# Three of eight shared-expert groups move from before the routed blocks to behind them, in a cross-attention and mixture-of-experts layer

## The chip, the cores and the metric

One core of a Trainium2 chip runs the kernel. The metric is the device time of one execution in microseconds (us), taken as the median of several runs.

## The reference

For 8 batches of 512 rows of 256 numbers (4096 tokens):

```
x = x + tanh(g_xattn) * cross_attention(layernorm(x), ctx)
h = layernorm(x)
tidx, tw = route(h)                       # 8 of 64 experts for each token
routed = sum over the 8: tw * (relu(h @ up[e])**2 @ down[e])
shared = relu(h @ shared_up)**2 @ shared_down      # 256 -> 512 -> 256, every token
out = x + tanh(g_ffn) * (routed + shared)
```

Everything is float32.

## The kernel before, in words

The attention stage takes the first 1900 us or so. It also routes the tokens, batch by batch: each token's normalised row is scattered to DRAM (`rows_in_blocks`), so that the rows of one expert lie in blocks of 128. The change is in the two stages behind it, each a block of its own (all engines meet between them). A *group* is a batch of 512 tokens, four tiles of 128.

**finish_routing** (lines 1316 to 1639) routes the last batch and computes the shared experts of all eight groups.

- POOL scatters the rows of the last two batches, 64 indirect DMAs in a row (L1419).
- PE works group by group: `turn` transposes the four normalised tiles (8 matmuls, L1445), `ups` makes the hidden rows (16 matmuls, L1458), `downs` multiplies back (32 matmuls, L1474). ACT copies the transposes and makes relu (L1504) and square (L1508).
- DVE normalises group after group into a ring of three buffers (L1541), adds the shared result to x (two additions of 512 columns a group, L1549), makes the block table (L1570 on), and calls `order`: three operations a tile (L1565, L1567, L1568) that bring a token's eight gates into the order of its slots (`gate8`). Here it does so for the second sixteen of 32 tiles.
- SP loads the shared weights and all `up` weights (L1393); then it waits until the last scatter has landed, loads four chunks of the `down` weights (L1379; a chunk is four experts, 512 KB), then the rows of the first eight blocks in four loads of 256 KB (L1406), and once the last group is transposed three more chunks.

**experts** (lines 1647 on) runs 320 blocks of 128 rows. Blocks 0 to 63 are the first block of each expert; blocks 64 to 319 are what overflows, 32 for each batch, their experts read from a table. Each engine has its program written out, with semaphores between them.

- For block i PE transposes the rows (L1807), multiplies block i-2 by its up weights (L1780) and block i-4 by its down weights (L1800).
- ACT copies the transposes (L1757), the up weights of the table's expert from block 64 on (L1752), and the even results (L1738); up to block 63 also relu (L1763).
- DVE squares (L1858), copies the odd results (L1832), from block 64 on also makes relu (L1854). One `order` operation (L1840, L1843, L1845) runs in each of the first 48 blocks, for the first sixteen tiles. From block 112 on one `combine` follows each block (L1825): x of a tile gains a gate times one gathered result, one of 256 in all.
- SP loads rows two blocks at a time (L1696), eight ahead, the remaining nine `down` chunks (L1716) in between, stores results four blocks at a time (L1703), and stores finished batches (L1708).
- POOL gathers the results of a tile's rows, 256 indirect DMAs of 128 rows of 1 KB (L1883). It starts when `ordered` has counted 48; a batch's first gathers wait for the stores of its blocks; gather n waits for combine n-8, as there are eight landing places.

SBUF is full: the gates and slots that `order` reads lie where the landing places and the result buffer `y` come to be.

Of the kernel before, what the change touches and what calls it, by code (L numbers as in the profile page):

```python
# [6 lines left out]
ALU = mybir.AluOpType  # L7
# [134 lines left out]
MORE = 4096  # L142
LATER = T_T // 2


# [423 lines left out]
def setup(nc, pers, rope, router, ins, wqk_dram, wv_dram):  # L569

    with ExitStack() as ctx:
# [18 lines left out]
        rope_loaded, rope_repeated, rope_turned = sem("rope_loaded"), sem("rope_repeated"), sem("rope_turned")  # L590
        norms, rows_loaded = Norms(nc, pers, sem, "first_"), sem("rows_loaded")

        def parts(part, n, c):
# [37 lines left out]
        def _(act):  # L631
            loads = sem("small_loads")
            act.dma_start(natural[:, 0], ins["cos"].rearrange("(t p) d -> p t d", p=P)).then_inc(rope_loaded, 16)
# [681 lines left out]

def finish_routing(nc, pers, ins, kept, router, up, down, xs_dram, table_dram, slots_dram, gates_dram):

    with ExitStack() as ctx:
# [37 lines left out]
        total = sb([P, T_T])  # L1356
        cells = sb([P, 2, TOP_K, E_R])
        whole = sb([P, E_R], mybir.dt.int32)
# [14 lines left out]
        gates_ready = sem("gates_ready")  # L1373
        all_loaded, last_kept = sem("all_loaded"), sem("last_kept")
        router.gathered()

# [8 lines left out]
        def _(sp):  # L1385
# [52 lines left out]
        def _(pe):  # L1438
# [23 lines left out]
            def downs(g):  # L1462
                n = g * E_S
                if g + 1 < N_G:
# [19 lines left out]
            router.rank(pe, last, ps_l[:])  # L1484
            for g in range(1, N_G):
                ups(g)
                downs(g)

        @block.scalar
        def _(act):  # L1490
# [19 lines left out]
            copies(0)  # L1510
            for g in range(N_G):
# [5 lines left out]
                if g + 1 < N_G:  # L1517
                    copies(g + 1)
                if g == 0:
                    router.keep_ranks(act, last, ps_l[:])  # L1520
                if g == 2:
                    router.keep_last(act, last_kept)

        @block.vector
        def _(dve):
# [35 lines left out]

            def order(tiles):
                for t in tiles:
                    c = cells[:, t % 2]
                    done(dve.tensor_tensor(c, router.of_tile(router.slot_all, t).unsqueeze(1).broadcast_to([P, TOP_K, E_R]),  # L1565
                                           kept.key[:, t].unsqueeze(2).broadcast_to([P, TOP_K, E_R]), ALU.is_equal))
                    done(dve.tensor_tensor(c, c, router.of_tile(router.gate_all, t).unsqueeze(1).broadcast_to([P, TOP_K, E_R]), ALU.mult))  # L1567
                    done(dve.tensor_reduce(kept.gate8[:, t], c, mybir.AxisListType.X, ALU.add))  # L1568

            def table():  # L1570
                dve.wait_ge(made, 4)
                held, named = cells[:, 0], cells[:, 1]
                for q in range(PACK):
# [73 lines left out]
def experts(nc, pers, ins, out, kept, router, up, down, xs_dram, y_dram):  # L1647

    with ExitStack() as ctx:  # L1649
# [8 lines left out]
        land = kept.more_part(0, TOP_K, D)  # L1658
        y = kept.more_part(TOP_K * D, YR, D)
        x_t = pers.x_nat[:, XR:XR + 4]  # L1660
        act_r = kept.part(2, P)
# [12 lines left out]
        y_in = [sem(f"y_in_{k}") for k in range(TOP_K)]  # L1674
        added, out_stored, ordered = sem("added"), sem("out_stored"), sem("ordered")

        def batch_of(i):
# [14 lines left out]
        def _(sp):  # L1692
# [7 lines left out]
            def store(i):  # L1700
                for parity in range(2):
                    sp.wait_ge(s_y[parity], (i + YC) // 2)
                sp.dma_start(four_blocks(y_dram, i),  # L1703
                             y[:, i % YR:i % YR + YC]).then_inc(y_stored[i % YR // YC], 16)

            def finish(b):
                sp.wait_ge(added, (b + 1) * BODY)
                sp.dma_start(out[b].rearrange("(t p) c -> p t c", p=P), pers.x1[:, b * GT:(b + 1) * GT]  # L1708
                             ).then_inc(out_stored, 16)

            for i in range(0, BLOCKS, XC):
                if i >= XR:
                    load(i)
                e = (i // XC + RING_END) * CHUNK
                if e < E_R:
                    sp.dma_start(down[:, e:e + CHUNK], ins["down_w"][e:e + CHUNK].rearrange("e p n -> p e n")  # L1716
                                 ).then_inc(down_loaded[e // CHUNK], 16)
                if i % YC == 0 and i >= 3 * YC:
                    store(i - 3 * YC)
                b = batch_of(i)  # L1720
                if b is not None and b >= 2 and (i - E_R) % BODY == LAG + 12:
                    finish(b - 2)
            for i in range(BLOCKS - 3 * YC, BLOCKS, YC):
                store(i)
            finish(B - 2)
            finish(B - 1)
            sp.wait_ge(out_stored, 16 * B)

        @block.scalar
        def _(act):  # L1730
# [3 lines left out]
            def keep(i):  # L1734
                act.wait_ge(s_dn, i + 1)
                if i >= YR:
                    act.wait_ge(y_stored[i % YR // YC], i // YR * 16)
                act.activation(y[:, i % YR], ps_y[:, i % 4, 0:D], ACT.Copy).then_inc(s_y[0], 1)  # L1738

# [24 lines left out]
            keep(BLOCKS - 4)  # L1764
            keep(BLOCKS - 2)

        @block.tensor
        def _(pe):
# [44 lines left out]
            for i in range(BLOCKS, BLOCKS + 4):  # L1813
                if i - 2 < BLOCKS:
                    project(i - 2)
                back(i - 4)

        @block.vector
        def _(dve):
# [8 lines left out]
            def keep(i):  # L1828
                dve.wait_ge(s_dn, i + 1)
                if i >= YR:  # L1830
                    dve.wait_ge(y_stored[i % YR // YC], i // YR * 16)
                dve.tensor_copy(y[:, i % YR], ps_y[:, i % 4, 0:D]).then_inc(s_y[1], 1)  # L1832

            def order(n):
                t, part = n // 3, n % 3
                each = [P, TOP_K, E_R]
# [11 lines left out]
            for i in range(BLOCKS):  # L1848
# [17 lines left out]
            for q in range(BODY - LAG, BODY):  # L1866
                combine(q, B - 2)
            for q in range(BODY):
                combine(q, B - 1)

        @block.gpsimd
        def _(pool):
# [12 lines left out]

            pool.wait_ge(ordered, 3 * LATER)
            for b in range(B):
# [11 lines left out]
def program(nc, ins, out):  # L1899
# [5 lines left out]
    slots_dram = nc.dram_tensor("slots_of_groups", [N_G - 1, P, GT * E_R], F32, kind="Internal").ap()  # L1905
    gates_dram = nc.dram_tensor("gates_of_groups", [N_G - 1, P, GT * E_R], F32, kind="Internal").ap()
    with ExitStack() as ctx:
        pers = Persistent(nc, ctx)
# [8 lines left out]
        down = ctx.enter_context(nc.sbuf_tensor("down_all", [P, E_R, D], F32))  # L1917
        finish_routing(nc, pers, ins, kept, router, up, down, xs_dram, table_dram, slots_dram, gates_dram)
        experts(nc, pers, ins, out, kept, router, up, down, xs_dram, y_dram)

# [16 lines left out]
```

## Time and profile before

| | us |
|---|---|
| runs shown | 2499.35, 2501.02, 2506.37 |
| median | 2501.02 |
| span of the profiled execution | 2497.7 |
| own time of the profiled execution | not listed among the three |
| finish_routing, from its first load to the first load of experts | 1906.0 to 2046.3 |
| experts, to the last PE matmul | 2046.3 to 2436.7 |
| gathers and combines behind the last matmul | 2436.7 to 2494.3 |

All times of day below are us from the start of the span. A row of a timeline reads: start, duration, engine, line, operation, output and inputs, count, and in brackets how long the engine was idle before it and what ended that.

### The profile page before, as it was taken

The numbers are of one execution on the slowest core, as the hardware profiler recorded it, in microseconds if no ns is written. First come the engines' busy times: TensorE is split into PE (matmuls) and PEld (weight loads), VectorE is DVE, ScalarE is ACT, GpSimd is POOL, SyncE is SP. The second block draws the span as 40 slices with busy tenths as digits, with TensorE's granted clock in tenths as the row PEclk, the third lists the DMA queues.
The fourth block names the chain that finished last, engine by engine and source line by source line (L and its number), as shares of the span: only waits on it lengthen the run. The fifth ranks groups of instructions, "written<-read, shape, count | busy, mean of one in ns | idle before, by whom it ended". The sixth has DMA issues, their size and how long they took to land. (4 is left out here: it accounts for less than half of the span.)

```text
span 2497.7 us, 40655 instructions
## 1 busy us (share of the span) xinstructions
PE 2279.6 (91%) x11366; PEld 1272.1 (51%) x11366; DVE 2022.6 (81%) x3507; ACT 1541.5 (62%) x2620; POOL 1733.2 (69%) x1515
## 2 busy tenths in 40 slices
PE   3999999999999999999999999999997989999990
PEld 2444445444444444454444444444443668987770
DVE  4778787988988898888889888988896757788883
ACT  4667666756676666667666766665662337766660
POOL 2777685588868886877798688868874700277776
PEclk9999999999999999999999999999998999999995
DMA  9533443111211111111111121111114447799994
GB/s 343 192 127 123 144 154 123 39 62 47 73 48 60 43 60 62 64 60 52 58 47 60 46 74 47 60 48 62 51 52 158 160 150 259 262 327 316 331 321 131
DMA packets 163057, 305.76 MB, mean 122 GB/s; under 512 B 19763, under 2 KB 99059, under 8 KB 160115
## 3 DMA queue, kind: packets, MB, share of 16 engines
q1 hardware_dynamic: 134706, 235.40, 27.6%
q0 software_dynamic: 24576, 67.14, 8.2%
q8 instruction: 105, 1.72, 0.3%
q14 instruction: 150, 1.22, 0.2%
q10 hardware_dynamic: 3520, 0.27, 0.1%
HBM read 172.99 MB, written 129.76 MB: 121 GB/s over the span
## 5 line engine op out<-in xcount | busy, mean ns | idle before, releaser
L1140 POOL TENSOR_SCALAR e<-e 128x1024 f32<-128x1024 f32 x512 | 707.7, 1382 | 319.2 <-ACT e L1048 265.9
L1048 ACT ACTIVATE e<-scores 128x1024 f32<-128x1024 f32 x512 | 525.0, 1025 | 425.9 <-PE scores L904 382.2
L1288 DVE TENSOR_TENSOR e_sum<-e_sum,e 128x1024 f32<-128x1024 f32 x384 | 590.6, 1538 | 100.6 <-POOL e L1140 100.3
L969 PE MATMUL ps_o<-e,v 128*64 128x512 f32 x2048 | 558.8, 624 | 7.9 <-POOL e L1140 7.9
L904 PE MATMUL scores<-q_t,k_t 64*128 64x512 f32 x3072 | 503.7, 433 | 15.5 <-issue 9.7
L904 PEld LDWEIGHTS scores<-q_t,k_t 64*128 64x128 f32 x3072 | 253.2, 188 | 376.4 <-issue 288.2
L1883 POOL DMA_INDIRECT more<-results_in_blocks,index x256 | 246.7, 964 | 247.3 <-DMA results_in_blocks<-more 165.5
L1066 ACT ACTIVATE k_sw<-ps_k 32x512 f32<-32x512 f32 x512 | 301.7, 589 | 53.9 <-PE ps_k L945 48.5
L1120 POOL DMA_INDIRECT rows_in_blocks<-room,r_index_now x192 | 257.4, 1340 | 48.9 <-issue 47.9
L1132 POOL TENSOR_TENSOR k_c<-k_c,k_sw 128x512 f32<-128x512 f32 x128 | 192.6, 1505 | 46.7 <-DVE k_sw L1273 43.9
L945 PE MATMUL ps_k<-ctx_t,wqk 128*128 128x512 f32 x768 | 215.2, 416 | 1.0 <-DVE ctx_t L1164 0.3
L930 PE MATMUL ps_v<-wv,ctx_t 128*128 128x512 f32 x768 | 212.7, 412 | 2.4 <-ACT v L1059 2.4
L969 PEld LDWEIGHTS ps_o<-e,v 128*64 128x64 f32 x2048 | 102.1, 135 | 190.5 <-issue 157.5
L1800 PE MATMUL ps_out<-down_all,room 128*128 (+1 forms) x640 | 194.0, 385 | 2.3 <-DVE room L1858 1.4
L930 PEld LDWEIGHTS ps_v<-wv,ctx_t 128*128 128x128 f32 x768 | 134.8, 188 | 72.2 <-issue 45.5
L945 PEld LDWEIGHTS ps_k<-ctx_t,wqk 128*128 128x128 f32 x768 | 137.3, 192 | 65.9 <-issue 39.2
L1825 DVE SCALAR_TENSOR_TENSOR x<-more,gate,x 128x256 f32<-128x256 f32 x256 | 123.1, 481 | 50.7 <-DMA more<-results_in_blocks,index 49.5
L1780 PE MATMUL ps_hid<-x_nat,room 128*128 128x128 f32 x1024 | 157.4, 276 | 1.3 <-DVE room L1854 1.2
L1005 PE MATMUL ps_y<-wo,o_n 128*128 128x256 f32 x512 | 148.3, 413 | 11.2 <-DVE x L1211 7.6
L1278 DVE TENSOR_TENSOR k_t<-k_c,k_t 128x512 fp32r<-128x512 f32 x128 | 122.6, 958 | 42.8 <-ACT k_t L1074 42.7
L1005 PEld LDWEIGHTS ps_y<-wo,o_n 128*128 128x128 f32 x512 | 89.3, 195 | 127.7 <-issue 110.3
L1757 ACT ACTIVATE x_nat<-ps_x 128x256 f32<-128x256 f32 x320 | 121.2, 379 | 49.3 <-PE ps_x L1807 45.3
(286 smaller groups left out, 3498.6 us busy)
## 6 DMA issues: line engine op xcount, KB each, us to landing
rows_in_blocks<-room SPq DMA_DIRECT2D x16, 2560.0 KB, 10.7
x_nat<-rows_in_blocks SPq DMA_DIRECT2D x160, 256.0 KB, 5.1
results_in_blocks<-more SPq DMA_DIRECT2D x80, 512.0 KB, 4.1
wqk<-wqk_pairs SPq DMA_DIRECT2D x65, 512.0 KB, 3.5
wv<-wv_quads SPq DMA_DIRECT2D x17, 1024.0 KB, 4.8
x_nat<-in_ctx SPq DMA_DIRECT2D x9, 1024.0 KB, 7.8
wo<-in_L_xattn_Wo SPq DMA_DIRECT2D x66, 128.0 KB, 3.3
down_all<-in_L_ffn_down_w SPq DMA_DIRECT2D x16, 512.0 KB, 6.1
```

The costliest lines, as they stand in the source:

```text
L904: mm = pe.matmul(scores[:, c % 2, hh * N:(hh + 1) * N], k_t[rows, att, kp, c * P:(c + 1) * P], q_t[rows, att, qp, :], start=(part == 0), s ...
L930: mm = pe.matmul(ps_v[:], ctx_t[:, a, cc, tile * P:(tile + 1) * P], wv[:, bb, cc], start=(k == 0), stop=(k == 5))
L945: mm = pe.matmul(ps_k[:], wqk[:, jj, bb, cc, 1], ctx_t[:, a, cc, half * N:(half + 1) * N], start=(k == 0), stop=(k == 5))
L969: mm = pe.matmul(ps_o[hh * DH:(hh + 1) * DH, :], v[:, tile, buf, hh * DH:(hh + 1) * DH], e[:, tile % 4, hh * N:(hh + 1) * N], start=(tile ...
L1005: mm = pe.matmul(ps_y[:, i, :], o_n[:, t * P:(t + 1) * P], wo[:, jj], start=True, stop=True)
L1048: act.activation(e[:, c % 4], scores[:, c % 2], ACT.Exp, scale=SCALE).then_inc(s_exp, 1)
L1066: st = act.activation(k_sw[to], ps_k[of], ACT.Copy)
L1120: pool.indirect_dma_start(xs_dram, bass.IndirectOffsetOnAxis(ap=router.index_now[:, t, k:k + 1], axis=0), router.rows[:, t], None).then_in ...
L1140: pool.tensor_scalar(e[:, c % 4], e[:, c % 4], EXP_HI, EXP_LO, ALU.min, ALU.max).then_inc(s_clip, 1)
L1288: dve.tensor_tensor(total, e[:, 0] if c == 2 else total, e[:, tile % 4], ALU.add).then_inc(s_sum, 1)
L1800: pe.matmul(ps_y[:, i % 4, 0:D], act_g[:, i % 4], w, start=True, stop=True).then_inc(s_dn, 1)
L1883: pool.indirect_dma_start(land[:, k], None, y_dram[0:blocks_of(b, k) * P, :], bass.IndirectOffsetOnAxis(ap=at, axis=0)).then_inc(y_in[k], 16)
```

## The change

The shared experts of groups 5, 6 and 7 leave finish_routing. Their rows are still normalised there, and stored to DRAM (`late_rows`). Behind the last routed block the rows and the shared weights are loaded into the room of the `up` weights, and PE, ACT and DVE compute the three groups; DVE adds them to x after combines 7, 19 and 31 of the last batch. All 96 `order` operations go into the first 88 blocks, the second sixteen tiles first. That holds `y` and the landing places for longer: the first 40 blocks keep their results in the room of the last eight `down` experts (`y_early`), and those two chunks are loaded at block 50, once the stores have emptied it.

```diff
+EARLY_G = 5
+LATE_G = N_G - EARLY_G
+SHARED_AFTER = (7, 19, BODY - 1)
+Y_MOVES = 40
...
 # finish_routing, SP
             sp.dma_start(kept.table[:], table_dram.rearrange("(a n) -> a n", a=1)).then_inc(table_in, 16)
+            for g in range(EARLY_G, N_G):
+                sp.wait_ge(x_normed, g + 1)
+                sp.dma_start(late_dram[g - EARLY_G], x_nat[:, g % RING].rearrange("p t n -> p (t n)")).then_inc(late_stored, 16)
             for k in range(GT):
                 sp.wait_ge(router.scattered[k], 16 * TOP_K * N_G)
...
-            sp.wait_ge(x_turned, N_G * C2)
+            sp.wait_ge(x_turned, EARLY_G * C2)
+            sp.wait_ge(late_stored, 16 * LATE_G)
             load_down(sp, range(ROUTING_END, RING_END))
...
 # finish_routing, PE and ACT: loops over range(N_G) become range(EARLY_G)
 # finish_routing, DVE
             normalise(3)
             shared(1)
+            normalise(4)
             table()
-            normalise(4)
+            normalise(5)
             shared(2)
-            normalise(5)
-            order(range(LATER, LATER + 3))
-            shared(3)
+            normalise(6)
             dve.wait_ge(last_kept, 1)
             scale_gates(slice(last * GT, N_G * GT))
             dve.wait_ge(gates_ready, 3)
-            normalise(6)
-            order(range(LATER + 3, LATER + 6))
+            shared(3)
+            normalise(7)
             shared(4)
-            normalise(7)
-            order(range(LATER + 6, LATER + 9))
-            shared(5)
-            order(range(LATER + 9, LATER + 13))
-            shared(6)
-            order(range(LATER + 13, T_T))
-            shared(7)
...
 # experts
+        def y_of(i, n=1):
+            home = y_early if i < Y_MOVES else y
+            return home[:, i % YR:i % YR + n]
+
+        def orders(i):
+            if i < YR:
+                return range(2 * i, 2 * i + 2)
+            return range(i + YR, i + YR + 1) if i + YR < 3 * T_T else range(0)
...
 # experts, SP, in the loop over blocks
-                if e < E_R:
+                if i == Y_MOVES + 10:
+                    for k in range(YR // YC):
+                        sp.wait_ge(y_stored[k], Y_MOVES // YR * 16)
+                    for late in range(E_R - YR, E_R, CHUNK):
+                        sp.dma_start(down[:, late:late + CHUNK], ...)
+                if e < E_R - YR:
                     sp.dma_start(down[:, e:e + CHUNK], ...)
...
-            for i in range(BLOCKS - 3 * YC, BLOCKS, YC):
-                store(i)
-            finish(B - 2)
-            finish(B - 1)
+            store(BLOCKS - 3 * YC)
+            sp.wait_ge(s_now, BLOCKS - E_R)
+            sp.wait_ge(s_up, E_R)
+            sp.dma_start(late_x[0], late_dram[0]...).then_inc(late_in[0], 16)
+            sp.dma_start(sup, ins["shared_up_w"]...).then_inc(shared_in, 16)
+            store(BLOCKS - 2 * YC)
+            sp.dma_start(sdn, ins["shared_down_w"]...).then_inc(shared_in, 16)
+            store(BLOCKS - YC)
+            for g in range(1, LATE_G):
+                sp.dma_start(late_x[g], late_dram[g]...).then_inc(late_in[g], 16)
+            for b in range(EARLY_G, B):
+                finish(b)
...
 # experts, ACT and DVE, in keep(i)
+                if i >= Y_MOVES:
+                    act.wait_ge(ordered, 3 * LATER)
...
 # experts, PE, behind the last block (ups and downs as in finish_routing; ACT likewise)
+            turn(0)
+            for g in range(LATE_G):
+                ups(g)
+                downs(g)
...
 # experts, DVE
-                if i < 3 * LATER:
-                    order(i)
+                for n in orders(i):
+                    order(n)
...
+            def add_shared(g, done):
+                for pair in range(2):
+                    n = g * 2 + pair
+                    dve.wait_ge(s_dn, BLOCKS + n + 1)
+                    if pair == 0:
+                        dve.wait_ge(added, done)
+                    ...
+                    dve.scalar_tensor_tensor(out=two, in0=ps_y[:, pair], scalar=pers.gates[:, 1:2], in1=two,
+                                             op0=ALU.mult, op1=ALU.add).then_inc(l_add, 1)
             for q in range(BODY):
                 combine(q, B - 1)
+                if q in SHARED_AFTER:
+                    add_shared(SHARED_AFTER.index(q), (B - 1) * BODY + q + 1)
...
 # experts, POOL
-            pool.wait_ge(ordered, 3 * LATER)
+            pool.wait_ge(ordered, 3 * T_T)
```

## Rows read from the trace of the kernel before

**Rows 1.** The page: the span, and POOL's busy tenths in 40 slices

```profile
span 2497.7 us, 40655 instructions
POOL 2777685588868886877798688868874700277776
```

**Rows 2.** Groups by line, POOL, 2177 to 2498: busy, mean ns, idle before

```profile
L1883 POOL DMA_INDIRECT more<-results_in_blocks,index x248 | 239.1, 964 | 82.7 <-issue 50.6 <-DVE x L1825 29.4 <-DMA results_in_blocks<-more 2.7
```

**Rows 3.** Timeline of POOL: the first and the ninth gather

```profile
2160.51 1.00 POOL L1883 DMA_INDIRECT more<-results_in_blocks,index  x1 [162.42 <-DMA results_in_blocks<-more]
...
2177.70 0.95 POOL L1883 DMA_INDIRECT more<-results_in_blocks,index  x1 [7.38 <-DVE x L1825]
```

**Rows 4.** Timeline of PE: groups 0, 4 and 7 of the shared experts, and block 8

```profile
1911.39 9.89 PE L1458 MATMUL ps_h<-down_all 128*128 128x512 f32 x16 [1.81 <-DMA down_all<-in_L_ffn_shared_down_w]
...
1991.77 7.20 PE L1474 MATMUL ps_s<-down_all 128*128 128x256 f32 x32 [0.48 <-ACT down_all L1508]
...
2022.61 7.20 PE L1474 MATMUL ps_s<-down_all 128*128 128x256 f32 x32 [0.48 <-ACT down_all L1508]
...
2038.02 7.20 PE L1474 MATMUL ps_s<-down_all 128*128 128x256 f32 x32 [1.35 <-ACT down_all L1508]
...
2056.84 0.64 PE L1807 MATMUL ps_x<-ident,x_nat 128*128 128x128 f32 x2 [3.61 <-DMA x_nat<-rows_in_blocks]
```

**Rows 5.** Timeline of SP's queue around the stage's end

```profile
1999.59 2.06 SPq L1379 DMA_DIRECT2D down_all<-in_L_ffn_down_w  x4
2001.69 2.10 SPq L1406 DMA_DIRECT2D x_nat<-rows_in_blocks  x4
2022.20 1.49 SPq L1379 DMA_DIRECT2D down_all<-in_L_ffn_down_w  x3
2046.30 2.04 SPq L1716 DMA_DIRECT2D down_all<-in_L_ffn_down_w  x4
```

**Rows 6.** DMA issues, 1998 to 2046: size, median us from issue to landing

```profile
x_nat<-rows_in_blocks SPq DMA_DIRECT2D x4, 256.0 KB, 7.6
```

**Rows 7.** Windows: length, busy us of PE, PEld, DVE, ACT, POOL; clock, DMA share, GB/s

```profile
2002.00:2010.00 8.00, 7.52 (x30) 4.75 (x29) 5.21 (x8) 4.67 (x8) 0.00 (x0) 1.00 1.08 367
...
2048.00:2060.00 12.00, 8.39 (x53) 7.40 (x52) 6.57 (x16) 5.55 (x18) 0.00 (x0) 0.87 1.05 352
...
2178.00:2437.00 259.00, 239.19 (x1648) 205.78 (x1646) 225.66 (x725) 169.02 (x512) 196.81 (x205) 0.99 0.96 322
2437.00:2498.00 61.00, 0.00 (x0) 0.00 (x0) 23.29 (x49) 0.00 (x0) 41.95 (x44) 0.52 0.42 125
```

**Rows 8.** Groups of POOL's scatters, 1970 to 1977 and 1977.2 to 1986

```profile
L1419 POOL DMA_INDIRECT rows_in_blocks<-down_all,index x5 | 5.4, 1084 | 1.5 <-issue 1.5
...
L1419 POOL DMA_INDIRECT rows_in_blocks<-down_all,index x7 | 6.7, 962 | 2.1 <-issue 2.1
```

**Rows 9.** Timeline of DVE: blocks with an order operation, then with relu

```profile
2076.47 0.29 DVE L1858 TENSOR_TENSOR room<-room 128x128 f32<-128x128 f32 x1 [0.18 <-ACT room L1763]
2076.68 0.68 DVE L1840 TENSOR_TENSOR e_cells<-more,key 128x512 f32<-128x512 f32 x1
2077.28 0.41 DVE L1832 COPY more<-ps_out 128x256 f32<-128x256 f32 x1
...
2141.57 0.29 DVE L1858 TENSOR_TENSOR room<-room 128x128 f32<-128x128 f32 x1
2142.34 0.29 DVE L1854 TENSOR_SCALAR room<-ps_hid 128x128 f32<-128x128 f32 x1 [0.48 <-PE ps_hid L1780]
```

**Rows 10.** Timeline of SP's queue: the tenth store (blocks 36 to 39)

```profile
2099.98 0.32 SPq L1703 DMA_DIRECT2D results_in_blocks<-more  x1
```

**Rows 11.** DMA issues, 2085 to 2125: size, median us from issue to landing

```profile
results_in_blocks<-more SPq DMA_DIRECT2D x9, 512.0 KB, 2.9
```

**Rows 12.** Timelines: ACT's last up-weight copy, PE's last matmuls, DVE's last combine

```profile
2432.28 0.41 ACT L1752 ACTIVATE room<-up_all 128x256 f32 x1
...
2435.97 0.69 PE L1800 MATMUL ps_out<-down_all,room 128*128 x2 [0.19 <-DVE room L1858]
...
2493.85 0.48 DVE L1825 SCALAR_TENSOR_TENSOR x<-more,gate,x 128x256 f32<-128x256 f32 x1 [0.74 <-DMA more<-results_in_blocks,index]
```

**Rows 13.** Groups by line and shape, 1800 to 2500: DVE's additions of shared results

```profile
L1549 DVE SCALAR_TENSOR_TENSOR x<-ps_s,gates,x 128x512 f32<-128x512 f32 x16 | 11.8, 748 | 30.2 <-PE ps_s L1474 30.1
```

**Rows 14.** Windows, as rows 7: clock behind an idle PE, and in the shared groups

```profile
1911.00:1917.00 6.00, 5.61 (x7) 2.52 (x8) 3.81 (x12) 1.23 (x2) 4.91 (x8) 0.50 1.10 345
1917.00:1923.00 6.00, 5.15 (x18) 2.46 (x17) 0.00 (x0) 4.11 (x8) 4.57 (x5) 1.00 1.05 334
1937.00:1999.00 62.00, 60.07 (x228) 40.10 (x227) 48.51 (x112) 24.64 (x43) 47.36 (x46) 1.00 0.46 156
```

More of the change, by code:

```diff
@@ L591, in setup @@
         norms, rows_loaded = Norms(nc, pers, sem, "first_"), sem("rows_loaded")
+        loads = sem("small_loads")
         def parts(part, n, c):
@@ L1463, in downs @@
                 n = g * E_S
[L1464 removed]
+                if g + 1 < EARLY_G:
                     turn(g + 1)
@@ L1484, in _ @@
             router.rank(pe, last, ps_l[:])
-            for g in range(1, N_G):
+            for g in range(1, EARLY_G):
                 ups(g)
@@ L1510, in _ @@
             copies(0)
-            for g in range(N_G):
+            for g in range(EARLY_G):
                 shared(g)
@@ L1560, in scale_gates @@
                                   ).then_inc(gates_ready, 1)
[L1562 to L1568, printed above, removed]
             def table():
                 dve.wait_ge(made, 4)
-                held, named = cells[:, 0], cells[:, 1]
+                held, named = (held_named[:, k].rearrange("p (g e) -> p g e", e=E_R) for k in range(2))
                 for q in range(PACK):
@@ L1659, in experts, with late_part @@
         y = kept.more_part(TOP_K * D, YR, D)
+        y_early = down[:, E_R - YR:E_R]
+        room_taken = 0
+        def late_part(*shape):
+            nonlocal room_taken
+            n = math.prod(shape) // D
+            a = up[:, room_taken:room_taken + n].rearrange("p e n -> p (e n)")
+            room_taken += n
+            return Routed.shaped(a, shape)
+        sup, sdn = late_part(C2, E_S * P), late_part(E_S, D)
+        late_x = [late_part(GT, D) for _ in range(LATE_G)]
+        late_t = [late_part(C2, TG) for _ in range(2)]
+        h_g, h_r = late_part(E_S, TG), late_part(2, TG)
         x_t = pers.x_nat[:, XR:XR + 4]
@@ L1675, in experts @@
         added, out_stored, ordered = sem("added"), sem("out_stored"), sem("ordered")
+        shared_in, late_in = sem("late_weights_in"), [sem(f"late_rows_in_{g}") for g in range(LATE_G)]
+        l_add = sem("l_add")
+        def y_of(i, n=1):
[5 more added lines that the diff above has]
+            return range(i + YR, i + YR + 1) if i + YR < 3 * T_T else range(0)
         def batch_of(i):
@@ L1765, in _, with copies, shared @@
             keep(BLOCKS - 2)
+            def copies(g):
+                for c in range(C2):
+                    act.wait_ge(s_turn, BLOCKS + g * C2 + c + 1)
+                    if g >= 2:
+                        act.wait_ge(s_up, BLOCKS + (g - 1) * E_S)
+                    act.activation(late_t[g % 2][:, c], ps_x[:, c], ACT.Copy).then_inc(s_xt, 1)
+            def shared(g):
+                n = g * E_S
+                for x in range(E_S):
+                    act.wait_ge(s_up, BLOCKS + n + x + 1)
+                    if n + x >= 2:
+                        act.wait_ge(s_g, BLOCKS + n + x - 1)
+                    act.activation(h_r[:, x % 2], ps_h[:, x % 2], ACT.Relu).then_inc(s_relu, 1)
+                    act.wait_ge(s_relu, BLOCKS + n + x + 1)
+                    if g > 0:
+                        act.wait_ge(s_dn, BLOCKS + g * 2)
+                    act.activation(h_g[:, x], h_r[:, x % 2], ACT.Square).then_inc(s_g, 1)
+            copies(0)
+            for g in range(LATE_G):
+                shared(g)
+                if g + 1 < LATE_G:
+                    copies(g + 1)
         @block.tensor
@@ L1816, in _, with turn, ups, downs @@
                 back(i - 4)
+            def turn(g):
+                pe.wait_ge(late_in[g], 16)
+                if g == 0:
+                    pe.wait_ge(s_xt, BLOCKS)
+                for c in range(C2):
+                    if g > 0:
+                        pe.wait_ge(s_xt, BLOCKS + (g - 1) * C2 + c + 1)
+                    for t in range(GT):
+                        mm = pe.transpose(ps_x[:, c, t * P:(t + 1) * P], late_x[g][:, t, c * P:(c + 1) * P], pers.ident[:])
+                    mm.then_inc(s_turn, 1)
+            def ups(g):
+                if g == 0:
+                    pe.wait_ge(shared_in, 32)
+                    pe.wait_ge(s_relu, BLOCKS)
+                pe.wait_ge(s_xt, BLOCKS + (g + 1) * C2)
+                n = g * E_S
+                for x in range(E_S):
+                    if n + x >= 2:
+                        pe.wait_ge(s_relu, BLOCKS + n + x - 1)
+                    for c in range(C2):
+                        mm = pe.matmul(ps_h[:, x % 2], sup[:, c, x * P:(x + 1) * P], late_t[g % 2][:, c],
+                                       start=(c == 0), stop=(c == C2 - 1))
+                    mm.then_inc(s_up, 1)
+            def downs(g):
+                if g + 1 < LATE_G:
+                    turn(g + 1)
+                if g == 0:
+                    for parity in range(2):
+                        pe.wait_ge(s_y[parity], BLOCKS // 2)
+                pe.wait_ge(s_g, BLOCKS + (g + 1) * E_S)
+                for pair in range(2):
+                    m = g * 2 + pair
+                    if m >= 2:
+                        pe.wait_ge(l_add, m - 1)
+                    for i in range(2):
+                        t = pair * 2 + i
+                        for x in range(E_S):
+                            mm = pe.matmul(ps_y[:, pair, i * D:(i + 1) * D], h_g[:, x, t * P:(t + 1) * P], sdn[:, x],
+                                           start=(x == 0), stop=(x == E_S - 1))
+                    mm.then_inc(s_dn, 1)
+            turn(0)
+            for g in range(LATE_G):
+                ups(g)
+                downs(g)
         @block.vector
@@ L1867, in _ @@
                 combine(q, B - 2)
+            def add_shared(g, done):
+                for pair in range(2):
+                    n = g * 2 + pair
+                    dve.wait_ge(s_dn, BLOCKS + n + 1)
+                    if pair == 0:
+                        dve.wait_ge(added, done)
+                    first = (EARLY_G + g) * GT + pair * 2
+                    two = pers.x1[:, first:first + 2, :].rearrange("p t n -> p (t n)")
+                    dve.scalar_tensor_tensor(out=two, in0=ps_y[:, pair], scalar=pers.gates[:, 1:2], in1=two,
+                                             op0=ALU.mult, op1=ALU.add).then_inc(l_add, 1)
             for q in range(BODY):
                 combine(q, B - 1)
+                if q in SHARED_AFTER:
+                    add_shared(SHARED_AFTER.index(q), (B - 1) * BODY + q + 1)
         @block.gpsimd
@@ L1917, in program @@
         down = ctx.enter_context(nc.sbuf_tensor("down_all", [P, E_R, D], F32))
-        finish_routing(nc, pers, ins, kept, router, up, down, xs_dram, table_dram, slots_dram, gates_dram)
-        experts(nc, pers, ins, out, kept, router, up, down, xs_dram, y_dram)
+        finish_routing(nc, pers, ins, kept, router, up, down, xs_dram, table_dram, slots_dram, gates_dram, late_dram)
+        experts(nc, pers, ins, out, kept, router, up, down, xs_dram, y_dram, late_dram)
 def kernel(**inputs):
```

32 lines of the change are left out of this document (21 added, 11 removed).

## The prediction

> **What bounds the kernel now.** I read the page's slices first, then POOL's groups by line, then the timelines backwards from the end. The slices (62 us each) show POOL in work from the first to the last, but for two empty ones near 2050 to 2150 [rows 1]. Behind them it issues gathers. From the ninth on these are 248, busy 239.1 us with 82.7 us idle before them, 7.4 us of that ahead of the ninth itself [rows 2, 3]; so 2177.70 + 239.1 + 82.7 - 7.4 = 2492.1 is where the last one ends. That is 1.27 us a gather, with no gap worth naming between the ninth and the last. The last combine comes at 2493.85 [rows 12]. **So the end is the ninth gather's start plus about 320 us**, whatever PE does in between: PE's 239 busy us of 259 and the DMA engines' share of 0.96 leave a little room [rows 7].
>
> What sets the ninth gather? It waits 7.38 us for a combine [rows 3], the first one, which DVE does in its program behind block 112. So block 112 sets the end, and what sets block 112 is when the blocks begin and how fast the first 112 go. Block 8 is turned at 2056.84 [rows 4]: 104 blocks in 120 us, 1.15 us each, a pace at which PE is full. Ahead of the blocks stand the shared groups: PE ends group 4 at 1991.77 + 7.20 = 1999.0 and group 7 at 2045.2, one group each 15.4 us (1991.77 and 2022.61 are two apart) [rows 4]. Behind the last matmul PE is empty for 60 us, at a clock of 0.52 [rows 7, 12].
>
> **What leaves the front.** Three groups, 46 us of PE. But the blocks can't start at 1999.0, as their rows can't. SP sees the last scatter landed at 1999.59, issues four down chunks and the rows of the first eight blocks [rows 5]; a row load lands 7.6 us after issue [rows 6], so block 0 starts near 2009.3 instead of 2046.3. And more queues up now. Before, that queue was empty again when SP began the blocks at 2046.30, as three chunks had gone out alone at 2022.20 [rows 5]. Now seven chunks, eight blocks' rows, four chunks of the block stage, and only then the rows of blocks 8 and 9 follow one another: 11 x 0.524 + 1.049 + 0.262 = 7.08 MB. The first row load tells the fixed part: it had 2.36 MB up to its own end, 6.4 us at 367 GB/s, and landed at 2009.3, so 3.3 us go to start and landing [rows 5 to 7]. Block 8's rows land at 1999.59 + 3.3 + 19.3 = 2022.2 at 367 GB/s, or 2023.0 at 352 [rows 7]. Against 2056.84 that is **34.2 us earlier** (33.8 to 34.6), not 46. From there the same loads follow as before, two chunks fewer.
>
> The scatters get faster: one takes 1084 ns on average while DVE orders, 962 ns beside little DVE work [rows 8]. Two of the three-tile orders ran beside scatters, some 9 scatters; with 0.12 to 0.2 us each that is **1.5 us** (0 to 1.7), and SP's wait ends that much sooner.
>
> **What is added at the front, at nothing.** Three stores of 512 KB by SP, behind the table and ahead of its wait for the scatters. They wait for DVE's eighth normalise, which follows group 3's addition, near 1986; the scatter wait ends at 1999.6, so 13 us cover it. If that cover were gone, each us of DVE would move the first down load. The table now follows normalise 4, 1.4 us later, and is read at block 64.
>
> **The blocks.** (a) Blocks 0 to 7 carry two orders each. One order costs DVE 0.60 us from start to next start [rows 9], so a block is near 1.75 us and DVE is through with block 7 by 2012 + 14 = 2026; PE needs these squares four blocks later and block 8's rows come at 2022 anyway. Nothing, up to 5 us if the row loads are no cover. (b) In blocks 8 to 63 one order rides in each. DVE had 0.18 us idle per block with one [rows 9]: nothing. (c) In blocks 64 to 87 relu is DVE's too. Behind its square DVE has 2142.34 - 2141.57 = 0.77 us, in every other block less a copy of 0.41, of which 0.08 overlaps its neighbour, as of the order's 0.68 [rows 9]; square 0.20 plus order 0.60 leaves the one just full and the other 0.36 over. That is 0.2 us a block, 4.8 us over 24 blocks, of which the slack of two relu buffers takes about 1: **+3.8 us** (3 to 5). (d) SP stops at block 50 until store 36 has landed. That store goes out at 2099.98 and lands 2.9 us later [rows 10, 11], at 2102.9; two chunks follow, then block 52's rows, 1.31 MB, 3.6 us, plus 3.3: 2109.8. At 1.15 us a block PE wants them at 2056.84 + 44 x 1.15 = 2107.4. **+2 us** (0 to 5, the upper end if PE's clock falls in the gap). Queued behind that wait are the next row loads and store 40, which isn't due before 2104. The chunks are needed at block 60. (e) The wait of `keep` for 48 orders is over at block 39 and first asked at 40; POOL's for 96 is over at block 87, and its first gather goes at block 100 or so: nothing for either.
>
> **The tail.** Gathers still end 320 us behind the ninth. PE must do three groups in the meantime (all in times of the trace before). SP issues rows and up weights when ACT has copied the last weights, 2432.7 [rows 12], then a result store, then the down weights: 2.1 MB. The gathers take 0.13 MB per 1.27 us beside them, which leaves 262 GB/s: 8 us + 3.3, so `ups` starts near 2444, PE having been idle 7 us. The clock will have fallen by then, so the first `ups` takes 9.9 us, as at 1911 [rows 4, 14]; group 0 is done at 2462.6, then 15.4 us each: 2478.0 and 2493.4. DVE asks for them after combines 231, 243 and 255, which at 1.27 us each are near 2464, 2479 and 2494.3. The first two just fit, and POOL has gathers in hand (it runs up to 8 ahead of the combines). The third: two additions of 0.75 us [rows 13] stand behind the last combine, **+1.5**, and about **1 more** for so narrow a fit (0 to 10). The stores of x and the last result stores are behind 0.5 to 1.6 MB more of SP's queue, but the last batch's gathers want these stores 10 us later.
>
> The gathers' landing is a cost of its own. In rows, the DMA share falls from 0.96 to 0.42 when the blocks end [rows 7], so 2.6 MB has room in the tail. The Trainium skill, DMA: Bandwidth & Descriptors, section "Issuing engines are not separate DMA queues", says that what SP and POOL issue shares the same 16 engines and interleaves; by it the gathers could pay for all late loads, 7 us by the rate in rows 7, and the time would be 2481.
>
> **Sum:** -34.2 - 1.5 + 3.8 + 2 + 1.5 + 1 = -27.4 us. The profiled execution's span is 2497.7 [rows 1]; its own time isn't listed. The median of the runs, 2501.0, is 3.3 above the span, and I take that as what lies around it: 2473.6.
>
> **Rivals.** *The blocks give it back.* The double orders, the stop at block 50 and a clock that falls in both gaps cost their upper ends: 5 for (a), 5 for (c), 7 for (d) in place of 5.8, which makes -16: 2485. For it: the 3.6 us gap before block 8 was followed by a clock below full [rows 4, 7]. Against: (a) lies beside a load that is late anyway. *Slower: the tail's clock stays at its lower level of 1.2 GHz.* A group then takes 31 us, and three from 2444 end at 2537, 43 us behind the last combine; with the additions the sum is -29.9 + 44.3, and the time 2515. It decides when the third group ends later than the last combine by 30 us. For it: the clock is 0.52 there now [rows 7], with PE idle. Against: the same groups, with the same short waits, ran at 1.00 from 1937 to 1999 after a start at 0.50 [rows 14]. The Trainium skill, TensorE: Matmul & The Clock Gate, section "HAM oscillation — how this bites in real kernels", says that waits for data between bursts can bring the lower level back each time; three groups whose rows come one by one would be such a case. *No gain:* late weights that come 25 us later than I reckon, or half the tail at the lower clock, leave it within 0.3% of 2501. *It doesn't do what it says:* the groups do leave the front, but if normalise 7 came after 1999 SP would hold the first loads; 13 us speak against it.
>
> **Numbers.** About 0.3%, 7.5 us, is what a measurement of this kernel can tell from no change. Forecast 0.78 (2469 to 2482), blocks give it back 0.10, slower 0.06, none 0.06. Faster 0.88, same 0.06, slower 0.06. The range takes in the forecast's ends, -34.6 - 1.7 + 3 + 0 + 1.5 below (2469, and 3 us for the two chunks missing early), and the first rival above: 2466 to 2490.
>
> **What would show it.** Right: block 8 turned near 2021; blocks 64 to 87 at 1.3 us; a gap of 2 us at block 52; the first combine near 2148 and the ninth gather right behind it; 248 gathers at 1.27 us; PE at 1.00 in groups 1 and 2 of the tail; two additions behind the last combine. Wrong: gaps between the gathers, a tail that ends on PE, or block 8 at 2030 or later.

## The result, and the profile after

The changed kernel takes 2477.86 us (median of 4 runs, 2474.75 to 2484.95) against 2503.08 for the kernel before (median of 4): 0.991 of it, 95% interval 0.9893 to 0.9927, 25.2 us less. The prediction was 2474 (2466 to 2490).

The profiled execution is the slowest of the four, and its page shows a span only 14.5 us shorter:

```profile
span 2483.2 us, 40656 instructions
```

So I lay the two traces over each other at a point that the change doesn't touch: the first of the 64 scatters of finish_routing. Timeline of POOL, the kernel before:

```profile
1913.27 1.10 POOL L1419 DMA_INDIRECT rows_in_blocks<-room,index  x1 [0.17 <-issue]
```

and the changed kernel:

```profile
1922.63 1.10 POOL L1428 DMA_INDIRECT rows_in_blocks<-room,index  x1 [0.17 <-issue]
...
2142.73 1.00 POOL L2009 DMA_INDIRECT more<-results_in_blocks,index  x1 [136.75 <-DMA results_in_blocks<-more]
...
2160.51 0.94 POOL L2009 DMA_INDIRECT more<-results_in_blocks,index  x1 [7.35 <-DVE x L1935]
```

The attention stage, the same code in both, came out 9.4 us longer in this execution. From the first scatter to the end of the span it is 2497.69 - 1913.27 = 584.4 us before and 2483.20 - 1922.63 = 560.6 after: **23.8 us less**, and all comparisons below are made so. The last two rows answer to [rows 3]: the ninth gather still waits some 7 us for the first combine, and comes 26.5 us sooner (237.9 from the first scatter, before 264.4).

The groups of POOL by line, from 2160 to the end, answer to [rows 2]:

```profile
L2009 POOL DMA_INDIRECT more<-results_in_blocks,index x248 | 239.2, 964 | 83.7 <-issue 51.5 <-DVE x L1935 30.3 <-DMA results_in_blocks<-more 1.9
```

Again 248 gathers with hardly more than their issue between them. Of the 30.3 us put down to DVE, 7.35 lie ahead of the ninth gather; of the rest all but two waits (0.92 and 0.70 us, among the blocks) are gaps of 0.3 us, as long as those put down to issue. What the ninth gather gained, the end gained, but for 2.7 us. The front, in the timelines of SP's queue and of PE, answers to [rows 4, 5]:

```profile
2007.51 2.04 SPq L1384 DMA_DIRECT2D down_all<-in_L_ffn_down_w  x4
2009.59 2.30 SPq L1414 DMA_DIRECT2D x_nat<-rows_in_blocks  x4
2011.99 3.04 SPq L1384 DMA_DIRECT2D down_all<-in_L_ffn_down_w  x3
2015.56 6.45 SPq L1743 DMA_DIRECT2D down_all<-in_L_ffn_down_w  x4
```

```profile
2001.18 7.20 PE L1483 MATMUL ps_s<-down_all 128*128 128x256 f32 x32 [1.35 <-ACT down_all L1517]
2016.84 1.91 PE L1869 MATMUL ps_x<-ident,x_nat 128*128 128x128 f32 x6 [8.45 <-DMA x_nat<-rows_in_blocks]
...
2031.64 0.69 PE L1869 MATMUL ps_x<-ident,x_nat 128*128 128x128 f32 x2 [6.00 <-DMA x_nat<-rows_in_blocks]
```

Read them with 9.4 us taken off. PE is through with group 4 at 2008.4, idles 8.45 us for block 0's rows, does blocks 0 to 7, and idles 6.0 us more for block 8's: the down chunks stand ahead of them on SP's queue, eleven in all.

The stop at block 50, on SP's queue and on PE:

```profile
2074.36 0.32 SPq L1723 DMA_DIRECT2D results_in_blocks<-down_all  x1
2074.72 0.43 SPq L1716 DMA_DIRECT2D x_nat<-rows_in_blocks  x1
2077.24 0.94 SPq L1740 DMA_DIRECT2D down_all<-in_L_ffn_down_w  x2
2078.22 0.52 SPq L1716 DMA_DIRECT2D x_nat<-rows_in_blocks  x1
```

```profile
2084.46 0.44 PE L1869 MATMUL ps_x<-ident,x_nat 128*128 128x128 f32 x2 [2.52 <-DMA x_nat<-rows_in_blocks]
...
2087.57 0.44 PE L1869 MATMUL ps_x<-ident,x_nat 128*128 128x128 f32 x2 [0.70 <-DMA x_nat<-rows_in_blocks]
```

SP waits 2 us for the store, then the chunks go first; PE idles 2.5 us for block 52's rows and 0.7 us more for later ones. In blocks 64 to 87 DVE's timeline has no idle bracket left, against [rows 9]:

```profile
2109.97 0.28 DVE L1966 TENSOR_SCALAR room<-ps_hid 128x128 f32<-128x128 f32 x1
2110.29 0.29 DVE L1970 TENSOR_TENSOR room<-room 128x128 f32<-128x128 f32 x1
2110.50 0.69 DVE L1952 TENSOR_TENSOR e_cells<-more,key 128x512 f32<-128x512 f32 x1
2111.10 0.28 DVE L1966 TENSOR_SCALAR room<-ps_hid 128x128 f32<-128x128 f32 x1
...
2112.56 0.28 DVE L1966 TENSOR_SCALAR room<-ps_hid 128x128 f32<-128x128 f32 x1
```

Two blocks take 2112.56 - 2109.97 = 2.59 us, 1.30 each. The tail, PE and DVE, against [rows 12, 13]:

```profile
2426.71 9.30 PE L1901 MATMUL ps_hid<-up_all 128*128 128x512 f32 x16 [5.05 <-DMA up_all<-in_L_ffn_shared_down_w]
...
2468.20 7.17 PE L1919 MATMUL ps_out<-up_all 128*128 128x256 f32 x32 [1.35 <-ACT up_all L1821]
```

```profile
2477.82 0.48 DVE L1935 SCALAR_TENSOR_TENSOR x<-more,gate,x 128x256 f32<-128x256 f32 x1 [0.81 <-DMA more<-results_in_blocks,index]
2478.41 1.41 DVE L1989 SCALAR_TENSOR_TENSOR x<-ps_out,gates,x 128x512 f32<-128x512 f32 x2
```

PE ends at 2475.4, 2.4 us ahead of the last combine, and only the two additions stand behind it. The windows of that stretch (columns as in [rows 7]) show the granted clock:

```profile
2424.00:2431.00 7.00, 4.29 (x5) 1.83 (x6) 2.42 (x5) 0.47 (x1) 5.43 (x6) 0.52 1.04 399
2431.00:2476.00 45.00, 41.99 (x156) 27.85 (x154) 21.44 (x43) 16.19 (x28) 34.08 (x36) 1.00 0.45 136
```

### The profile page after: what moved, and what is told of

Same layout as the page of the kernel before. It is cut to its first block and busy times, and to the rows that moved or that the text cites. A ratio compares the mean times of both kernels' runs of the same rounds, so it can differ in the third digit from the quotient of the medians.

```text
span 2483.2 us, 40656 instructions
## 1 busy us (share of the span) xinstructions
PE 2292.6 (92%) x11366; PEld 1279.9 (52%) x11366; DVE 2015.4 (81%) x3507; ACT 1540.6 (62%) x2620; POOL 1726.7 (70%) x1515
## 5 line engine op out<-in xcount | busy, mean ns | idle before, releaser
L1869 PE MATMUL ps_x<-ident,x_nat 128*128 128x128 f32 x640 | 126.4, 280 | 35.9 <-DMA x_nat<-rows_in_blocks 35.1
```

## The experiments

All in one table, in us. The last five columns count from the first scatter; block n stands for the start of ACT's copy of its transposes. Each row is one profiled execution, so a difference of a us or two in it can be chance. Medians with their spread are given below for the kernels that ran several times; e5, e6 and e9 ran once.

| run | first scatter | span | to the end | block 8 | block 64 | ninth gather | last combine |
|---|---|---|---|---|---|---|---|
| before | 1913.3 | 2497.7 | 584.4 | 144.3 | 208.1 | 264.4 | 580.6 |
| changed | 1922.6 | 2483.2 | 560.6 | 109.7 | 176.8 | 237.9 | 555.2 |
| e1 no move | 1915.1 | 2509.5 | 594.4 | 145.0 | 213.2 | 273.9 | 590.6 |
| e2 two groups | 1914.9 | 2477.7 | 562.8 | 113.5 | 178.7 | 240.3 | 557.4 |
| e3 rows first | 1916.9 | 2470.8 | 553.9 | 101.0 | 172.9 | 233.6 | 548.5 |
| e4 no stop | 1922.6 | 2480.4 | 557.9 | 108.3 | 174.4 | 235.1 | 552.5 |
| e5 tail off | 1916.4 | 2475.6 | 559.2 | 108.0 | 178.7 | 239.7 | 555.4 |
| e6 early orders | 1919.4 | 2474.5 | 555.1 | 108.2 | 176.1 | 234.6 | 549.7 |
| e7 block 106 | 1914.8 | 2474.5 | 559.7 | 108.1 | 178.2 | 232.7 | 549.8 |
| e8 rows, split, third | 1913.1 | 2463.6 | 550.5 | 102.0 | 169.7 | 230.5 | 546.7 |
| e9 block 106, own wait | 1916.2 | 2471.8 | 555.6 | 108.2 | 179.0 | 233.5 | 550.2 |
| e10 all | 1912.4 | 2454.1 | 541.6 | 99.9 | 166.5 | 220.6 | 537.8 |

**e1, the groups stay in front.** Is the move the gain, and what does the rest cost?

```diff
-EARLY_G = 5
+EARLY_G = 8
...
             normalise(7)
-            shared(4)
+            for g in range(4, N_G):
+                shared(g)
```

(and the late loads, matmuls and additions are gone).

> All eight shared groups stay in front of the blocks; the moved orders, the results of the first 40 blocks in the room of the last down experts and the stop at block 50 stay as in the changed kernel. Times are from the first of the 64 scatters of the stage to the end of the span (584.4 us before, 560.6 changed). My theory: the other parts of the change only cost, 3.7 us at block 50, 4.3 us in blocks 64 to 87, 0 to 5 us for the double orders in blocks 0 to 7: 592 to 597, and 2511 to 2516 us as a whole. Rival (taking the orders out of the front is worth something by itself): 584 or less, 2503 or less.

594.4 us, and 2513.3 as a whole (2508.4 to 2523.1; ratio 1.0032, 1.0016 to 1.0048). The rest of the change costs 10 us by itself in the profiles and 7.4 in the medians (2505.9 before, in the same rounds), as my theory had it. Block 8 comes less than 1 us later than before, so the double orders are not what costs, and from there to the ninth gather 8.7 us are lost: 4.8 in blocks 48 to 64 and 4.4 in blocks 64 to 112, with half a us won elsewhere. The move itself is thus worth 594.4 - 560.6 = 33.8 us.

**e2, two groups.** Does PE's end still set the front?

```diff
-EARLY_G = 5
-SHARED_AFTER = (7, 19, BODY - 1)
+EARLY_G = 6
+SHARED_AFTER = (7, BODY - 1)
...
             shared(4)
+            shared(5)
```

> Only groups 6 and 7 move behind the blocks. My theory: with three groups gone the front is no longer bound by PE but by the rows of blocks 0 and 8 behind the down chunks on SP's queue, so PE's 15.4 us of the third group lie almost hidden: block 8 about 2 us later than in the changed kernel, 560.6 + 2 = 562.6 us from the first scatter (561 to 566). Rival (PE's end sets the start of the blocks, each group worth its 15.4 us): 576.

562.8, where I had 562.6, in part by luck: block 8 came 3.7 us later than in the changed kernel, not 2, and 1.5 of them came back at the stop. PE's timeline of this kernel shows why the third group was worth 2 us and not 15: at block 8 it still waits for rows.

```profile
2017.07 0.63 PE L1870 MATMUL ps_x<-ident,x_nat 128*128 128x128 f32 x4 [1.11 <-PEq L1322]
...
2027.65 0.69 PE L1870 MATMUL ps_x<-ident,x_nat 128*128 128x128 f32 x2 [2.79 <-DMA x_nat<-rows_in_blocks]
```

As a whole it has a ratio of 0.9912 (0.9878 to 0.9945), not to be told from the changed kernel's.

**e3, rows first.** Is it the queue that holds block 8?

```diff
+            for i in range(0, XR, XC):
+                sp.dma_start(pers.x_nat[:, i:i + XC], ...)
             load_down(sp, range(0, ROWS_END))
             sp.wait_ge(last_kept, 1)
             load_down(sp, range(ROWS_END, ROUTING_END))
-            for i in range(0, XR, XC):
-                sp.dma_start(pers.x_nat[:, i:i + XC], ...)
...
-            load_down(sp, range(ROUTING_END, RING_END))
...
-                e = (i // XC + RING_END) * CHUNK
-                if e < E_R - YR:
+                e = (i // YC + ROUTING_END) * CHUNK
+                if i % YC == 0 and e < E_R - YR:
```

> The rows of blocks 0 to 7 go out ahead of the first four down chunks, and the later chunks go out one for every four blocks instead of seven at once and then one for every two. My theory (block 8 waits for 7.08 MB on one queue): the first rows land 5 us sooner and the 6 us gap before block 8 closes, but the double orders in blocks 0 to 7 come out from behind it: block 8 some 6 to 9 us sooner, 553 to 557 us from the first scatter. Rival (the bytes up to block 56 are the limit, in whatever order): block 64 where it was, 560 us. Rival (DVE's double orders set block 8): 2 us at most, 559.

Block 8 comes 8.7 us sooner and the end 6.7 (2471.0 as a whole, ratio 0.9866, 0.9832 to 0.99). The queue held it. But 4.8 of the 8.7 us are lost again by block 64, in small waits for rows and at block 52, so the rival of the bytes holds for a part. At the ninth gather the kernel is 4.3 us ahead; the other 2.4 of the 6.7 us are a shorter stretch from there to the end, which I can't put down to the edit. PE's timeline, with what is left of block 8's wait, a small one behind it, and block 52's:

```profile
2017.47 0.44 PE L1868 MATMUL ps_x<-ident,x_nat 128*128 128x128 f32 x2 [0.80 <-DMA x_nat<-rows_in_blocks]
...
2031.08 0.44 PE L1868 MATMUL ps_x<-ident,x_nat 128*128 128x128 f32 x2 [0.53 <-DMA x_nat<-rows_in_blocks]
...
2074.10 0.66 PE L1868 MATMUL ps_x<-ident,x_nat 128*128 128x128 f32 x2 [3.79 <-DMA x_nat<-rows_in_blocks]
```

**e4, no stop.**

```diff
-                if i == Y_MOVES + 10:
+                if i == Y_MOVES + 14:
```

> SP waits for the stores of the first 40 blocks at block 54 instead of 50, when they have landed. My theory (the stop itself makes the rows of block 52 late): the 3.7 us lost between blocks 48 and 56 come back, 557 us from the first scatter. Rival (the two chunks ahead of the rows make them late, wherever they are issued): 1 us or less comes back, 560.

557.9. From block 48 to 64 it takes 19.5 us, against 21.6 in the changed kernel and 17.9 before: 2.1 of the 3.7 us come back, and 1.6 stay, with a wait of 1.35 us for rows, now at block 56. Both were right for a part: the stop made the rows late, and so do two chunks in a row (e8, which issues them apart, takes 18.4 us from block 48 to 64). As a whole: ratio 0.9884 (0.9855 to 0.9912), which overlaps the changed kernel's.

**e5, no tail.** The edit leaves out the loads, matmuls and additions behind the last block.

```diff
-            turn(0)
-            for g in range(LATE_G):
-                ups(g)
-                downs(g)
...
-                if q in SHARED_AFTER:
-                    add_shared(SHARED_AFTER.index(q), (B - 1) * BODY + q + 1)
```

> The loads, matmuls and additions of the three groups behind the blocks are left out, so the output lacks their shared experts; the rest is the changed kernel. Times are from the first scatter of the stage to the end (560.6 us changed). My theory: the tail costs 1.5 us behind the last combine (5.4 us from its start to the end becomes 3.8) and about 1 us in the gathers (ninth to last 314.6 becomes 313.4): 557.9. Rival (the late loads slow the gathers much more, hidden so far): ninth to last 310 or less. Rival (only the two additions cost): 559.0 with the gathers unchanged.

From the last combine's start to the end it takes 3.82 us instead of 5.38, and from the ninth gather to the last 313.0 instead of 314.6. The first 1.6 us are the two additions. The second are not the tail's: from the start of the last block's copy on, the gathers take the same in the kernel before, in the changed kernel and here, with the same 14.6 us between them:

```profile
L1883 POOL DMA_INDIRECT more<-results_in_blocks,index x48 | 45.8, 954 | 14.6 <-issue 12.8 <-DVE x L1825 1.8
L2009 POOL DMA_INDIRECT more<-results_in_blocks,index x48 | 45.9, 957 | 14.6 <-issue 12.2 <-DVE x L1935 2.4
L1989 POOL DMA_INDIRECT more<-results_in_blocks,index x48 | 45.9, 957 | 14.6 <-issue 13.4 <-DVE x L1917 1.2
```

What differs lies among the blocks, and is within what kernels that issue their gathers alike differ by. So the rival that only the two additions cost is the one that holds. The whole came to 559.2, near its 559.0, but that is chance: this execution lost 5.4 us at the stop instead of 3.7 and reached the ninth gather 1.8 us later.

**e6, twelve orders at the front.**

```diff
             shared(4)
+            order(range(LATER, LATER + FRONT))
...
-            return range(i + YR, i + YR + 1) if i + YR < 3 * T_T else range(0)
+            return range(i + YR, i + YR + 1) if i + YR < 3 * (T_T - FRONT) else range(0)
```

with FRONT = 4 tiles.

> Twelve of the 96 order operations (four tiles) run at the end of finish_routing, while DVE waits for the first rows, so that the last order falls into block 75 instead of 87. My theory: each order in a block with relu on DVE costs 0.2 us, the twelve give back 1.8 to 2.4 us at block 112, and the 2 us by which block 0 starts later hide behind the wait for block 8's rows: 558.5 us from the first scatter. Rival (relu on DVE makes blocks 64 to 87 slow, with or without an order): no change, 560.6.

Block 0 starts 1.3 us later, block 8 does not. From block 64 to 112 it takes 54.5 us, in the changed kernel 56.8, before 52.5: 2.3 us back for twelve orders. Behind the last order DVE waits for PE again:

```profile
2116.43 0.29 DVE L1976 TENSOR_SCALAR room<-ps_hid 128x128 f32<-128x128 f32 x1 [0.55 <-PE ps_hid L1852]
```

The end came at 555.1, more than 2.3 sooner, as the gathers were 2.2 us shorter too in this execution; that part I can't put down to the edit.

**e7, the first combine at block 106.**

```diff
-LAG = 16
+LAG = 10
```

> The first combine follows block 106 instead of 112. My theory (the end is the ninth gather plus 320 us, and the ninth gather waits for the first combine alone): 6 blocks of 1.10 us sooner, 560.6 - 6.6 = 554.0 us from the first scatter, gathers from ninth to last still 312 to 315. Rival (the gathers then run into the stores of their batch, seven times): ninth gather 6.6 us sooner, ninth to last longer by as much, 560.

Half of it held. The ninth gather came 5.2 us sooner than in the changed kernel, though block 64 was 1.4 later; ninth to last 314.4; the last combine came 5.4 sooner. But the end came only 0.8 sooner: 10.0 us now lie behind the last combine's start. As a whole: 2473.5 us (2471.9 to 2476.3; ratio 0.988, 0.9864 to 0.9897). DVE's timeline says what came in its place, which neither theory had:

```profile
2464.57 0.48 DVE L1935 SCALAR_TENSOR_TENSOR x<-more,gate,x 128x256 f32<-128x256 f32 x1 [0.80 <-DMA more<-results_in_blocks,index]
2466.95 0.75 DVE L1989 SCALAR_TENSOR_TENSOR x<-ps_out,gates,x 128x512 f32<-128x512 f32 x1 [1.90 <-PE ps_out L1919]
2470.40 0.75 DVE L1989 SCALAR_TENSOR_TENSOR x<-ps_out,gates,x 128x512 f32<-128x512 f32 x1 [2.70 <-PE ps_out L1919]
```

The last block ends where it did (its copy at 494.6, changed 493.9), so PE's three groups end where they did, and the 2.4 us that they had to spare are used up.

**e8, rows first, chunks split, third addition after combine 29.** To e3 came

```diff
-SHARED_AFTER = (7, 19, BODY - 1)
+SHARED_AFTER = (7, 19, 29)
...
-                if i == Y_MOVES + 10:
+                if i in (Y_MOVES + 14, Y_MOVES + 18):
...
                     add_shared(SHARED_AFTER.index(q), (B - 1) * BODY + q + 1)
+                    dve.wait_ge(l_add, 2 * (SHARED_AFTER.index(q) + 1))
```

> The order of loads of the run with the rows first (553.9 us), the last two down chunks at blocks 54 and 58, one each, and the third addition of shared results after combine 29 instead of 31. My theory: 553.9 less 3 us at blocks 48 to 60 less 1.4 us behind the last combine: 549.5 us. Rival (the bytes up to block 60 are the limit): block 64 where the run with the rows first had it, 552.5.

550.5. Block 64 comes 3.1 us sooner than in e3, and 3.82 us lie behind the last combine's start. 2466.9 as a whole (2465.3 to 2472.3; ratio 0.9863, 0.9846 to 0.988), a ratio not to be told from e3's.

**e9, an own wait for the late down weights**, on top of e7:

```diff
-                    pe.wait_ge(shared_in, 32)
+                    pe.wait_ge(shared_in, 16)
...
+                    pe.wait_ge(shared_dn_in, 16)
```

> As the run with the first combine at block 106 (559.7 us from the first scatter, 10.0 of them behind the start of the last combine), but PE's first hidden rows of the tail wait for the shared up weights alone, and the down weights have a wait of their own. My theory: that run gained at the ninth gather and lost it as PE's three groups ended 6 us behind the last combine; PE now starts 4.4 us sooner, and up to 2.3 more if its clock doesn't fall, so that 5.4 to 6 us stay behind the last combine: 555.2. Rival (the tail is held by the landing of the rows or by DVE): 10 us as before, 559.7.

555.6, with 5.37 us behind the last combine's start. PE has 0.83 us of idle ahead of the first hidden rows instead of 5.2 in e7, and they take 7.1 us, not 9.9:

```profile
2418.05 7.10 PE L1901 MATMUL ps_hid<-up_all 128*128 128x512 f32 x16 [0.83 <-ACT up_all L1809]
```

**e10, all of it** (e8, e7 and e9 in one kernel).

> All that helped in one kernel: rows first and chunks spread out, the last two chunks at blocks 54 and 58, the first combine at block 106, an own wait for the late down weights, the third addition after combine 29. My theory: 550.5 us of the run without the last two steps, less 6.6 us at the ninth gather: 544 us from the first scatter, 2460 us as a whole. Rival (PE's three groups end the tail, as with block 106 alone): 548 or more.

541.6; as a whole 2459.8 us (2455.8 to 2463.7, five runs) against 2503.3: ratio 0.9827, 95% interval 0.9814 to 0.9841. This beats both kernels, the changed one by some 18 us. I had 544 and a ninth gather 6.6 us sooner than in e8; it came 9.9 sooner, but 3.2 of these were there at block 64, where neither of the two added steps acts. The third group's additions wait for nothing, and two combines follow them:

```profile
2448.21 1.41 DVE L1989 SCALAR_TENSOR_TENSOR x<-ps_out,gates,x 128x512 f32<-128x512 f32 x2
2449.65 1.07 DVE L1935 SCALAR_TENSOR_TENSOR x<-more,gate,x 128x256 f32<-128x256 f32 x2
```

## Why the prediction was right, and which of its steps missed

- **The frame** held: the end is the ninth gather plus a fixed stretch, 322.7 us (before 320.0). It holds only while PE's tail has time to spare, and e7 shows where it stops. That 3.3 us lie around a span was wrong: own time less span is 1.7 to 1.9 us in all runs here, so the profiled execution before was the one of 2499.35 us, the shortest; as the sum was added to the median, that did no harm.
- **The front**, 34.2 + 1.5 us: block 8 came 34.5 us sooner in the profiled execution, and 36.0 to 36.3 in e4 to e7 and e9, which have the same loads at the front. e2 and e3 show that SP's queue set it, not PE. The clock did fall behind both idle stretches, as the first rival had it: the granted clock was 0.50 from 2016 to 2021 and from 2031 to 2035. The first lies beside the wait for block 8's rows; the second was there before too (0.50 from 2057 to 2059), and blocks 8 to 12 took 5.8 us in both kernels. The scatters: 31 of them from a little before group 2's additions to the last averaged 1048 ns before and 1000 ns after, and the last one came 1.45 us sooner.
- **Orders beside relu**, 3.8 us: blocks 64 to 112 took 4.3 us more, and e6 got back 2.3 by half of them. The double orders at blocks 0 to 7 cost nothing, as said; where nearly no row wait covers them, in e3, PE waited for DVE 0.6 us in all between blocks 8 and 48.
- **The stop at block 50**, 2 us, is the step that missed, a term that I sized too low: 3.7 in the profiled execution, 4.8 to 6.0 in e5, e7 and e9. I had counted the two chunks' transfer once, ahead of block 52's rows; e4 shows that the pair also delays the rows behind them, 1.6 us without any stop. Where it was dearest, in e9, PE idled 4.16 us ahead of block 52, which was turned at 2079.47, and the granted clock fell right behind that gap. Windows of e9:

```profile
2068.00:2080.50 12.50, 8.34 (x61) 7.32 (x60) 7.75 (x19) 5.87 (x20) 0.00 (x0) 1.00 0.79 248
2080.60:2083.90 3.30, 3.30 (x15) 2.94 (x14) 2.11 (x5) 1.50 (x5) 0.00 (x0) 0.50 0.89 325
```

- **The tail**, 2.5 us: 2.7, of which 1.5 lie behind the last combine, as forecast. The rest of the fit is luck: the 1 us that I gave PE's narrow fit was not needed, and 1.2 us between the ninth gather and the last came in its place, among the blocks, where POOL waited 0.92 and 0.70 us for two combines. The Trainium skill, DMA: Bandwidth & Descriptors, section "Issuing engines are not separate DMA queues", says that SP's loads and POOL's gathers interleave on the same 16 engines; these were full while both ran (DMA share 1.04 from 2424 to 2431), but e5 shows no price for the chain of gathers, where I had worked out up to 7 us.
- **The slower rival** did not come about. The granted clock was at its lower level at the start of the first hidden rows, which took 9.3 us (0.52 on average from 2424 to 2431), and 1.00 from there on, with waits of 0.5 to 1.35 us between the groups' steps. The Trainium skill, TensorE: Matmul & The Clock Gate, section "HAM oscillation — how this bites in real kernels", ties the fall to waits for data, and e9 agrees: with 0.83 us of wait in place of the 5.2 in e7 the same rows took 7.1 us, at 1.00.

By the steps: -34.5 at block 8, -0.5 from there to block 48, +3.7 at the stop, +4.3 and 0.5 up to the first combine, +2.7 from the ninth gather to the end: -23.8, all that was measured, and 27.4 forecast.

What stays open: the gathers from ninth to last took 312.3 to 314.6 us in kernels that issue them alike. The spread is for the most part in the gathers' own time, 237.8 us (e5) to 240.3 (e4) for the 248, with 75.2 to 76.4 us idle between them in all twelve profiles; why they take longer in one execution than in another isn't shown. Nor is why the stop cost 3.7 us in one execution and up to 6.0 in others with the same loads there.

## What to carry to other kernels

Work that leaves a busy engine is worth only what the next limit lets through: three groups of 15.4 us gave 34 (e1), the third only 2 (e2), since the loads behind them had queued up. Order the loads on a queue by when each is needed, and give each a wait of its own; here the two were worth 6.7 us (e3) and 4.1 (e9 against e7), more than the last group. When work moves into an idle tail, write down the time to spare there, as the next gain elsewhere will be limited by it.

## What the runs showed of the hardware that I had not expected

The attention stage, the same code in all, reached the first scatter at 1912.4 to 1922.6 us in the twelve profiles, a spread of 10 us. That is more than any single step here but the front, so steps of a few us were read from a point behind it and not from whole times.

2.6 MB of loads beside the gathers left their pace as it was: 48 gathers of 957 ns on average with the loads, 957 without them (e5).
